# Eight input loads whose DRAM block holds the rows of partitions p, p + 16, p + 32 and so on side by side

## The chip, the cores and the metric

One Trainium2 chip, all 8 of its cores, one launch. The metric is the device time of the slowest core in microseconds (us). Cores 0 to 3 are on one die, cores 4 to 7 on the other. MB and GB/s are decimal; KB in the profile's list of DMA issues is 1024 bytes.

## The reference

The input is 512 samples of 30 fields with 128 float32 values each, and a 128 x 128 matrix W for each of the 435 pairs of fields (i < j):

```python
v_i = feature_emb[:, idx_i]
v_j = feature_emb[:, idx_j]
proj = jnp.einsum('bpd,ped->bpe', v_i, W)
return proj * v_j
```

So each pair is one 128 x 128 by 128 x 512 product (in the kernel's orientation), multiplied by the other field element by element. The output is 435 results of 128 x 512 float32.

## The kernel before, in words

The pairs are split over the cores without communication: each core has 54 whole pairs and a half one, works on 13 fields, and reads its weights and fields from a DRAM tensor of its own, `in_dram`, which the host lays out. Everything stays float32, and every input and every result has its own place in SBUF, so nothing is overwritten except the eight PSUM banks.

**Loads.** `LOADS` lists eight loads. Load k brings the weights of its steps (1, 2, 3, 3, 9, 11, 13 and 12 steps, the last load with the half pair's matrix too) and one or two fields. The host writes load k as one block of DRAM, 128 rows one after the other, and the row of partition p holds all that this load brings to partition p: 2.5 KB in load 0, 5 KB in load 1, 3.5 KB in loads 2 and 3, 8.5 KB in load 4, 9.5 KB in load 5, and 10.5 KB in loads 6 and 7. SyncE (SP) issues the eight loads back to back from line 154, waits for nothing, and each load has its own semaphore `loaded[k]`, awaited at 16. The array `inputs` in SBUF has the same columns as the blocks.

**Steps.** TensorE (lines 182 to 185) does step t when the load that brings its weight is there, and when the bank of step t - 8 has been multiplied. A float32 matmul shows in the trace as two weight loads and two matmuls. VectorE (lines 198 to 203) multiplies the bank by the other field into `results`. Which columns a step reads comes from a table of 56 words, loaded by ScalarE's queue (line 158), as one row on one partition.

**Stores.** ScalarE issues 13 stores of four steps each (1 MiB, rows of 8 KB) and a last one of two and a half steps (rows of 5 KB), line 168. It issues none before `loaded[5]` is complete (line 162, `STORES_AFTER = 5`), then each as soon as its steps are multiplied. Each store's block of `out_dram` also holds 128 rows in order of p.

Six warm-up matmuls on zeros (line 175) run before the first load lands. The change touches the load loop of `build` and the host's loop that lays the blocks out in `kernel`. The slices, the semaphores, the table and the stores are as they are here.

Of the kernel before, what the change touches and what calls it, by code (L numbers as in the profile page):

```python
# [12 lines left out]
DIM = 128  # L13
# [44 lines left out]
STEPS = sum(n for _, n in LOADS)  # L58
STORES = (4,) * 13 + (2,)
STORES_AFTER = 5  # L60

WARM_UP = 6

# [49 lines left out]
def build(nc, in_dram, table_dram, out_dram):  # L113
    with ExitStack() as ctx:  # L114
# [21 lines left out]
        def words(engine, first):  # L136

            _, got = nc.values_load_multi_w_load_instructions(
                table[0:1, first:first + WORDS], engines=(engine,), min_val=0, max_val=(INPUT_COLS << 16) - 1,
                skip_runtime_bounds_check_because=IN_RANGE)  # L140
            return list(got)
# [7 lines left out]
        @block.sync  # L149
        def _(sp):  # L150
            for k in range(len(LOADS)):
                a, b = LOAD_COL[k], LOAD_END[k]
                block_of = in_dram[DIM * a:DIM * b].rearrange("(p c) -> p c", p=DIM)
                sp.dma_start(inputs[:, a:b], block_of).then_inc(loaded[k], 16)

        @block.scalar
        def _(act):
            act.dma_start(table[:, :], table_dram[:, :]).then_inc(table_loaded, 16)

            act.wait_ge(loaded[STORES_AFTER], 16)
            for g in range(len(STORES)):
# [102 lines left out]
```

## Time and profile before

| | |
|---|---|
| median of 3 runs | 68.57 us (68.36 to 68.82) |
| the profiled execution's own time | 68.25 us |
| its span, slowest core (6) | 66.5 us |
| spans of all cores | 65.2 to 66.5 us |
| DMA bytes per core | 7.01 MB read, 14.29 MB written |

The span runs from the first to the last instruction of a core; the profiled execution's own time is 1.75 us longer than it. In the profile a stretch's DMA share is the mean busy share of the core's 16 DMA engines, and GB/s is what they moved together. Queue q1 is SyncE's (the loads), queue q10 is ScalarE's (the table and the stores). PE is TensorE's matmul, PEld its weight load, DVE is VectorE.

### The profile page before, as it was taken

The page shows a single profiled execution, that of the slowest core. Times are in us where ns is not written, and L with a number is a line of the kernel's source. Part 1 is how long each engine was busy: PE and PEld are TensorE (multiplying, and loading weights), DVE is VectorE, ACT ScalarE, POOL GpSimd, SP SyncE. Part 2 cuts the span into 40 slices and gives each one's busy share as a digit, 9 for nine tenths or more (in the row PEclk, how much of TensorE's full clock was granted, in tenths as well). Part 3 has the DMA queues.
Part 4 walks back from the last instruction along what each step waited for, and adds up shares of the span by engine and source line. Part 5 has one row for each costly group of instructions (what it writes and reads, how often), then busy time and mean ns, then how long its engine had stood idle before and what let it go on. Part 6 is the DMA issues. An engine that isn't in the chain of part 4 may idle for free.

```text
span 66.5 us, 532 instructions; the slowest of 8 cores (65.2 to 66.5 us)
## 1 busy us (share of the span) xinstructions
PE 52.8 (79%) x122; PEld 24.2 (36%) x122; DVE 37.7 (57%) x56; POOL 0.2 (0%) x4
## 2 busy tenths in 40 slices
PE   3959999999999999999999999999999990000000
PEld 3931433444444444444444444444444430000000
DVE  0000434888878777877877788887877784000000
POOL 1000000000000000000000000000000000000000
PEclk9999999999999999999999999999999999955555
DMA  0999999999999999999999999999999999999930
GB/s 0 190 329 232 247 324 304 331 314 348 346 337 324 378 437 416 414 419 345 340 350 380 360 340 345 360 340 360 355 360 335 360 340 345 350 355 346 316 149 12
DMA packets 3172, 21.33 MB, mean 321 GB/s; under 512 B 354, under 2 KB 354, under 8 KB 994
## 3 DMA queue, kind: packets, MB, share of 16 engines
q10 hardware_dynamic: 2018, 14.29, 60.1%
q1 hardware_dynamic: 1152, 7.01, 33.6%
q8 instruction: 1, 0.02, 0.1%
q14 instruction: 1, 0.01, 0.0%
HBM read 7.01 MB, written 14.29 MB: 320 GB/s over the span
## 4 chain that ended last, share of the span: by engine, by line
PE 68%; DMA 6%; DVE 6%; DVEq 2%; issue 1%
PE projections L184 68%; DMA inputs<-in_dram 6%; DVE results L202 6%; DVEq L202 1%; DVEq L114 1%; DVEq L206 0%
## 5 line engine op out<-in xcount | busy, mean ns | idle before, releaser
L184 PE MATMUL projections<-inputs 128*128 x108 | 49.4, 619 | 0.9 <-DMA inputs<-in_dram 0.8
L202 DVE TENSOR_TENSOR results<-projections,inputs 128x512 f32<-128x512 f32 x54 | 37.2, 691 | 16.9 <-PE projections L184 13.4
L184 PEld LDWEIGHTS projections<-inputs 128*128 128x128 f32 x108 | 21.2, 199 | 28.6 <-issue 28.6
L175 PE MATMUL projections<-zeros 128*128 128x128 f32 x12 | 2.9, 434 | 1.0 <-DVE zeros L193 1.0
L175 PEld LDWEIGHTS projections<-zeros 128*128 128x128 f32 x12 | 2.6, 329 | 1.0 <-DVE zeros L193 1.0
L193 DVE MEMSET zeros<- 128x128 f32 x1 | 0.2, 165 | 0.8 <-PEq L245 0.8
L188 PE MATMUL projections<-inputs 128*128 x2 | 0.6, 379 | 0.0
L188 PEld LDWEIGHTS projections<-inputs 128*128 128x128 f32 x2 | 0.4, 190 | 0.5 <-issue 0.5
L206 DVE TENSOR_TENSOR results<-projections,inputs 128x256 f32<-128x256 f32 x1 | 0.4, 415 | 0.0
L245 POOL MEMSET const-bfloat16-1.0<- 128x1 bf16 x1 | 0.1, 102 | 0.0
L245 POOL MEMSET const-uint8-127<- 128x1 uint8 x1 | 0.1, 101 | 0.0
L245 POOL MEMSET const-float32-0.0<- 128x1 f32 x1 | 0.1, 99 | 0.2 <-issue 0.2
L245 POOL MEMSET const-float32-1.0<- 128x1 f32 x1 | 0.1, 98 | 0.0
## 6 DMA issues: line engine op xcount, KB each, us to landing
out_dram<-results ACTq DMA_DIRECT2D x13, 1024.0 KB, 12.9
inputs<-in_dram SPq DMA_DIRECT2D x2, 1344.0 KB, 20.7
inputs<-in_dram SPq DMA_DIRECT2D x1, 1216.0 KB, 14.9
inputs<-in_dram SPq DMA_DIRECT2D x1, 1088.0 KB, 12.6
inputs<-in_dram SPq DMA_DIRECT2D x2, 448.0 KB, 7.8
inputs<-in_dram SPq DMA_DIRECT2D x1, 640.0 KB, 5.7
out_dram<-results ACTq DMA_DIRECT2D x1, 640.0 KB, 10.5
inputs<-in_dram SPq DMA_DIRECT2D x1, 320.0 KB, 3.8
```

Of the source, the lines that this page charges most:

```text
L114: with ExitStack() as ctx:
L175: pe.matmul(bank(BANKS - 1)[:, 0:DIM], zeros[:, :], zeros[:, :], start=True, stop=True)
L184: pe.matmul(bank(t), weight(t), column(word, t, BATCH), start=True, stop=True).then_inc(projected, 1)
L188: pe.matmul(bank(STEPS)[:, 0:HALF], weight(STEPS), column(word, STEPS, HALF), start=True, stop=True).then_inc(projected, 1)
L193: dve.memset(zeros[:, :], 0.0).then_inc(warm_up_zeroed, 1)
L202: dve.tensor_tensor(results[:, t * BATCH:(t + 1) * BATCH], bank(t), column(word, t, BATCH), ALU.mult).then_inc(multiplied, 1)
L206: dve.tensor_tensor(results[:, STEPS * BATCH:RESULT_COLS], bank(STEPS)[:, 0:HALF], column(word, STEPS, HALF), ALU.mult).then_inc(multiplie ...
L245: nc = bacc.Bacc("TRN2", target_bir_lowering=False, num_devices=CORES)
```

## The change

The host writes the rows of a block in another order: for e from 0 to 15 the eight rows of the partitions e, e + 16, ..., e + 112. The load's source view puts them back in order of the partition: its outermost dimension is now r, of size 8 with a step of one row, the next is e, of size 16 with a step of eight rows, and the last is the row. Before, it was 128 rows in order. The destination is the same slice of `inputs`, the bytes and the values that arrive in each partition are the same, and so are the eight issues and what waits for them. `ENGINES` is a name for the number 16 and sets nothing else.

```diff
+ENGINES = 16
...
                 a, b = LOAD_COL[k], LOAD_END[k]
-                block_of = in_dram[DIM * a:DIM * b].rearrange("(p c) -> p c", p=DIM)
+
+                block_of = in_dram[DIM * a:DIM * b].rearrange("(e r c) -> r e c", e=ENGINES, r=DIM // ENGINES)
                 sp.dma_start(inputs[:, a:b], block_of).then_inc(loaded[k], 16)
...
-            blocks.append(np.concatenate(parts, axis=1).reshape(-1))
+            rows = np.concatenate(parts, axis=1).reshape(DIM // ENGINES, ENGINES, -1)
+            blocks.append(rows.transpose(1, 0, 2).reshape(-1))
```

## Rows read from the trace of the kernel before

**Rows 1.** The cores: span and mean granted clock of four, and of the dies.

```profile
core 2: 66.4 us, clock 0.920
core 3: 65.2 us, clock 0.932
...
core 6: 66.5 us, clock 0.936
core 7: 65.8 us, clock 0.966
die 0 (median of its cores): 66.0 us, clock 0.943
die 1 (median of its cores): 65.9 us, clock 0.932
```

**Rows 2.** The page's 40 slices of 1.66 us, core 6.

```profile
PE   3959999999999999999999999999999990000000
...
DMA  0999999999999999999999999999999999999930
GB/s 0 190 329 232 247 324 304 331 314 348 346 337 324 378 437 416 414 419 345 340 350 380 360 340 345 360 340 360 355 360 335 360 340 345 350 355 346 316 149 12
```

**Rows 3.** Stretches of core 6: length, busy us by engine, clock, DMA share, GB/s.

```profile
1.50:18.30 16.80, 15.86 (x37) 7.80 (x37) 7.60 (x11) 0.00 (x0) 1.00 0.99 293
18.30:28.00 9.70, 9.70 (x24) 4.22 (x23) 7.60 (x13) 0.00 (x0) 1.00 0.98 384
28.00:55.00 27.00, 26.74 (x64) 11.74 (x62) 21.86 (x32) 0.00 (x0) 1.00 1.01 356
55.00:64.00 9.00, 0.00 (x0) 0.00 (x0) 0.51 (x2) 0.00 (x0) 0.66 0.96 330
64.00:66.50 2.50, 0.00 (x0) 0.00 (x0) 0.00 (x0) 0.00 (x0) 0.50 0.08 33
```

**Rows 4.** The page's DMA issues: count, KB each, median us from issue to landing.

```profile
out_dram<-results ACTq DMA_DIRECT2D x13, 1024.0 KB, 12.9
inputs<-in_dram SPq DMA_DIRECT2D x2, 1344.0 KB, 20.7
inputs<-in_dram SPq DMA_DIRECT2D x1, 1216.0 KB, 14.9
...
inputs<-in_dram SPq DMA_DIRECT2D x1, 640.0 KB, 5.7
...
inputs<-in_dram SPq DMA_DIRECT2D x1, 320.0 KB, 3.8
```

**Rows 5.** Who waited for whom, core 6: us in total, times, longest.

```profile
DVE results L202 <- PE projections L184: 13.4, 27, 6.2
...
PE projections L184 <- DMA inputs<-in_dram: 0.8, 1, 0.8
```

**Rows 6.** The chain that ended last, in order of time: start, us, what.

```profile
0.73 3.84 DMA inputs<-in_dram
...
4.80 2.07 PE projections L184 x2
...
6.98 43.05 PE projections L184 x96
```

**Rows 7.** The page's packets of the whole span, by size and by queue.

```profile
DMA packets 3172, 21.33 MB, mean 321 GB/s; under 512 B 354, under 2 KB 354, under 8 KB 994
...
q10 hardware_dynamic: 2018, 14.29, 60.1%
q1 hardware_dynamic: 1152, 7.01, 33.6%
```

**Rows 8.** ScalarE's queue from 0 to 18 us: packets, MB, share.

```profile
q10 hardware_dynamic: 2, 0.00, 0.0%
```

**Rows 9.** Shorter stretches of core 6: two of loads alone, one mixed, one of stores.

```profile
2.00:10.00 8.00, 7.06 (x16) 3.65 (x15) 1.37 (x2) 0.00 (x0) 1.00 1.01 271
10.00:18.00 8.00, 8.00 (x19) 3.46 (x19) 5.93 (x10) 0.00 (x0) 1.00 0.99 328
22.00:28.00 6.00, 6.00 (x16) 2.65 (x15) 4.70 (x8) 0.00 (x0) 1.00 1.00 413
30.00:60.00 30.00, 24.74 (x59) 10.83 (x57) 20.71 (x31) 0.00 (x0) 0.97 1.01 350
```

**Rows 10.** ScalarE's DMA issues in the timeline: first four, the last one.

```profile
18.26 4.67 ACTq L168 DMA_DIRECT2D out_dram<-results  x4
...
55.54 0.34 ACTq L168 DMA_DIRECT2D out_dram<-results  x1
```

## The prediction, made before the changed kernel ran

> **What bounds the kernel now.** I read the cores first [rows 1]: all eight spans lie between 65.2 and 66.5 us and the dies agree, so core 6 can stand for all. Then the slices [rows 2]: TensorE is at 9 tenths up to slice 33 and then has nothing to do for seven slices, while the DMA row stays at 9 tenths from slice 2 to slice 38. What ends the span is the 16 DMA engines, which are never idle; TensorE is done 11 us earlier. The chain of waits follows TensorE's matmuls through most of the span, and that misleads here: it shows what released the last store, not what that store queued behind. The stretches say where the bytes go [rows 3]: from 1.5 to 18.3 us loads alone, at 293 GB/s (4.92 MB); to 28 us the rest of the loads beside the first stores, 384 GB/s; to 64 us stores alone, 356 and then 330 GB/s. These products with the last 0.08 MB give the 21.3 MB of the two queues. The last store is issued at 55.54 us [rows 10] and the span ends 11 us later; a 1 MiB store takes 12.9 us to land [rows 4], although the bytes alone need about 3 us at 350 GB/s: ten of those are queue.
>
> So a microsecond of DMA work is a microsecond of span, and TensorE has about 10 us of slack against the queue. It waits for a load only once, 0.8 us [rows 5].
>
> **What the change adds and removes, as instructions.** None. SP still issues eight loads, of the same bytes and row lengths, and the engines do the same 110 + 12 matmuls and 55 products. Two things differ: which rows are neighbours in DRAM, and the shape that the load hands to the DMA machinery: 8 x 16 x row instead of 128 x row on the source side, 128 x row still on the destination side.
>
> **How many DMA engines a load runs on.** This is the step on which the forecast hangs. The packet counts show how a transfer is divided [rows 7]. SP's queue has 1152 packets for eight loads, 144 each: 128 rows and 16 more. ScalarE's has 2018: the 14 stores at 144 make 2016, which leaves 2 for the table, and indeed up to 18 us, before any store, that queue shows exactly 2 packets [rows 8]. A transfer of 128 rows thus has 16 closing packets, and the table, whose outermost size is 1, has one row and one closing packet. The short packets agree: 22 transfers x 16, plus 2, are the 354 under 512 bytes. I read the closing packets as one for each engine that took part, and the number of engines as bounded by the outermost size of the transfer's two views. With the source's outermost size at 8, a load can be dealt to 8 engines only. The rows show the counts for outermost sizes of 1 and 128, none for a source of 8 against a destination of 128, so 8 is a choice between two readings: 8 (the smaller side decides) or 16 (the destination, or the rows as a whole, decides).
>
> The Trainium skill, DMA: Bandwidth & Descriptors, section "Why a DMA increments its semaphore by 16 and not by 1", says that the engine count is the largest number up to 16 that divides the slowest dimension of both access patterns as the instruction carries them, and that these are the lowest-numbered engines. By that rule the changed loads have 8 and the sum below holds; the counts of 16 and 1 in this trace agree with it.
>
> **The sum if the loads use 8 engines.** The stores still use all 16. The eight busy engines then carry all the loads and half the stores: 7.01 / 8 + 14.29 / 16 = 0.876 + 0.893 = 1.769 MB each. Before, each carried 21.3 / 16 = 1.331 MB. The other eight carry 0.893 MB and finish early. The end goes by the eight, as a store has landed only with its slowest share. In three stretches like those of before, per loaded engine:
>
> - Loads alone. The first store waits for load 5; before, 4.92 MB had moved by then [rows 3], which is 0.615 MB per engine of eight. The unknown is the rate of one engine once the other eight are silent. Lower bound: the rate per engine of before, 293 / 16 = 18.3 GB/s (what limits it is the engine itself). Upper: what an engine is seen to do when reads and writes mix, 413 / 16 = 25.8 [rows 9] (what limits it is shared, and halving the engines frees it). Loads alone ran at 271 and 328 GB/s in two stretches [rows 9], both at a DMA share near 1, so the engines were occupied but waiting on something. I take the middle, 22: 28.0 us (bounds 33.6 and 23.8).
> - The rest of the loads beside stores. 2.09 MB of loads are 0.261 MB per engine. If the queues are served packet by packet, a store row of 8 KB goes with a load row of 10.5 KB, so 0.199 MB of stores pass beside them. 0.460 MB at the mixed rate, 25.8: 17.8 us (at 21.9 it is 21.0).
> - Stores alone: 0.893 - 0.199 = 0.694 MB. Lower bound 350 / 16 = 21.9 GB/s [rows 9], upper again 25.8. I take 24, since the other eight engines run dry after TensorE's end: 28.9 us (bounds 31.7 and 26.9).
>
> Together 74.7 us. Before the first bytes lie 1.5 us, and after the last full stretch some 2 us of draining [rows 3], which gives a span of 78.2 us. The profiled execution's own time was 1.75 us above its span, so 79.95 us; that execution is 0.3 us below the median shown, inside the spread of the runs. I say 80.0 us. With all low rates it is 33.6 + 52.7 + 3.5 + 1.75 = 91.5 us, with all at 25.8 it is 73.8 us. The highest slice of all, 437 GB/s [rows 2], is 27.3 per engine: 1.769 MB take 64.8 us, and even that gives 70.0 us, 1.5 us above the median. So with 8 engines it is slower at any rate that the trace shows.
>
> The Trainium skill, HBM Reference, section "Specifications (TRN2)", says that a core streaming alone gets about 425 GB/s and that two sharing a stack get about 358 each. By its upper figure (26.6 per engine) the same sum would be an estimated 71.8 us. The load stretch here, 293 GB/s with all cores running, stays below both.
>
> **What TensorE does meanwhile.** It becomes late, which the queue hides. At 8 x 22 = 176 GB/s load 4 (3.02 MB up to its end) is there near 20 us and load 5 between 26 and 29 us. Steps run at 43.05 / 48 = 0.90 us [rows 6]. Step 9 waits for load 4 and step 18 starts at about 28 us; TensorE ends near 28 + 36.5 x 0.90 = 61 us, 6 to 7 us later than before, against a queue that ends at 78. The stores start at 26 to 29 instead of 18.3 us [rows 10], with four or more ready. The eight loaded engines have a backlog from then on. If that cover were gone, the time would go by 61 + 1 + the 3.6 us of one store and so below 68 us. The longer waits early may also keep the granted clock low for a while; 10 us of slack cover it.
>
> **Rivals.** (1) No change in the way of working: the loads still run on 16 engines, and a row's place in its block makes no difference, since each row is one packet of 2.5 to 10.5 KB in either layout. For it: the rows alone don't decide which side counts. Against it: the table's single closing packet. Time 68.5 us, within 1% of before.
>
> (2) Faster: the loads keep 16 engines, each finds its rows in one piece of memory, and reads get quicker. The place is the first stretch, where loads alone make 293 GB/s though the same engines do 413 in the mixed stretch [rows 3, 9], so there is room. At 413 the 4.92 MB need 11.9 instead of 16.8 us, and the stores, which a backlog always follows, end up to 4.9 us sooner: at best 63.6 us, with half of it 66.1. It decides if the stretch rises above about 305 GB/s (0.7 us, 1%). Against it: it needs 16 engines, and the rows of several KB are long beside any gain at their ends.
>
> (3) Slower with 16 engines: the 16 rows read at one time now lie eight rows apart and hinder one another. The lowest slice within the loads is 232 GB/s [rows 2]; at that the stretch needs 21.2 us, 4.4 more, so 72.9 us. Nothing in the profile speaks for it, since before too the rows lay at equal distances.
>
> **How the numbers follow.** 8 engines: 0.84, with 80.0 us as the time and 71 to 91 us as its range. Rival 1: 0.10. Rival 2: 0.04. Rival 3: 0.02. The range of the likeliest case with rival 3 holds a little over 8 in 10, so 71 to 91 us is the range given. A difference of 1% is about what a measurement of this kernel can tell from none. Faster by over 1%: 0.04; within: 0.10; slower: 0.86.
>
> **What would show it.** SP's queue with 8 x (128 + 8) = 1088 packets and 290 under 512 bytes in all; with 16 engines it stays 1152 and 354. A DMA share near 0.5 while loads run alone, at 146 to 206 GB/s; a share of 1 while loads and stores mix; and a share near 0.5 again at the end. First store at 26 to 29 us, TensorE waiting for loads 1, 4 and 5, its end near 61 us. If q1 has 1152 packets, the prediction is wrong at its first step; if it has 1088 and the time is outside 71 to 91 us, an engine's rate was mis-sized.

## The result: 95.3 us, 40% slower, and beyond the forecast range

| | before | after |
|---|---|---|
| median | 68.54 us (68.19 to 69.73, 7 runs) | 95.33 us (94.55 to 95.81, 7 runs) |
| ratio | | 1.396 [1.388, 1.403] |
| profiled execution, its span | 68.25, 66.5 us | 95.36, 93.6 us |

The forecast was 80.0 us with 71 to 91 as its range: the direction is right, the size is not. The profiled execution's time lies among the other six. Its granted clock was lower than before (0.858 and 0.882 in the medians of the dies, where it was 0.943 and 0.932); in the PEclk row below, the clock of TensorE in tenths, it falls in or after slices in which TensorE had nothing to do.

The page of the kernel after, core 6, its 40 slices (2.34 us each), packets and queues, the lines that answer to [rows 2, 7]:

```profile
PE   5753299690009999399990399999999970000000
...
PEclk9999999999855699999999759999999999555555
DMA  0555455545555445499999999999999979655541
GB/s 8 150 134 123 117 130 124 139 100 115 119 117 112 100 108 125 110 282 331 348 352 322 341 385 358 355 401 365 354 340 322 382 329 420 287 214 214 217 207 59
DMA packets 3108, 21.33 MB, mean 228 GB/s; under 512 B 290, under 2 KB 290, under 8 KB 930
...
q1 hardware_dynamic: 1088, 7.01, 28.8%
```

The packets come first: 1088 is 8 x (128 + 8), and 290 short ones are 8 x 8 + 14 x 16 + 2. Each load closes with 8 packets where it had 16 [rows 7]. The DMA row says the same in another way: for the first 17 slices, in which only loads run, the mean share of 16 engines is 0.5; in the last slices, in which the eight work off their half of the stores, it is 0.5 again. The surprise stands in the GB/s row: two halves of the same share, but 100 to 150 GB/s in the first and 207 to 217 in the last. The same number of busy engines reads here at little over half of the rate at which it writes.

The stretches of the same kernel and core (length, busy us by engine, clock, DMA share, GB/s), answering to [rows 3]:

```profile
1.50:39.30 37.80, 23.78 (x48) 10.21 (x47) 12.46 (x18) 0.00 (x0) 0.91 0.50 117
39.30:53.00 13.70, 9.70 (x22) 4.10 (x22) 7.52 (x11) 0.00 (x0) 0.98 0.99 322
53.00:75.00 22.00, 21.97 (x48) 9.84 (x49) 15.57 (x23) 0.00 (x0) 0.93 0.99 362
75.00:82.00 7.00, 1.63 (x5) 0.57 (x3) 2.07 (x4) 0.00 (x0) 0.85 0.82 343
82.00:91.50 9.50, 0.00 (x0) 0.00 (x0) 0.00 (x0) 0.00 (x0) 0.50 0.50 212
```

Loads alone take 37.8 us at 117 GB/s, 14.6 GB/s for each of eight engines, where 16 engines took 16.8 us at 18.3 each. In the last full stretch the eight do 212 / 8 = 26.5 each. What TensorE waited for (us in total, times, longest), answering to [rows 5], and its restarts in the chain that ended last (start us, us), to [rows 6]:

```profile
PE projections L186 <- DMA inputs<-in_dram: 18.0, 6, 7.0
```

```profile
4.74 48.13 DMA inputs<-in_dram
...
53.03 22.33 PE projections L186 x48
```

TensorE's waits for loads grew from 0.8 to 18.0 us; it ends near 76 us, and the span ends 17 us later, so the queue is still what ends last.

### The profile page after: what moved, and what is told of

The parts are those of the page before. It is cut to its first block, busy times and chain, and to the rows that moved or that the text cites. A ratio compares the mean times of both kernels' runs of the same rounds, so it can differ in the third digit from the quotient of the medians.

```text
span 93.6 us, 532 instructions; the slowest of 8 cores (80.5 to 93.6 us)
## 1 busy us (share of the span) xinstructions
PE 57.5 (61%) x122; PEld 25.2 (27%) x122; DVE 37.8 (40%) x56; POOL 0.2 (0%) x4
## 3 DMA queue, kind: packets, MB, share of 16 engines
q1 hardware_dynamic: 1088, 7.01, 28.8%
## 4 chain that ended last, share of the span: by engine, by line
DMA 51%; PE 24%; SPq 4%; DVE 1%; issue 1%; DVEq 1%
DMA inputs<-in_dram 51%; PE projections L186 24%; SPq L156 4%; DVE results L204 1%; DVEq L115 1%; DVEq L204 0%; DVEq L208 0%
## 5 line engine op out<-in xcount | busy, mean ns | idle before, releaser
L186 PE MATMUL projections<-inputs 128*128 x108 | 54.2, 660 | 18.0 <-DMA inputs<-in_dram 18.0
L186 PEld LDWEIGHTS projections<-inputs 128*128 128x128 f32 x108 | 22.2, 212 | 49.5 <-issue 49.5
L190 PE MATMUL projections<-inputs 128*128 x2 | 0.6, 379 | 0.0
L190 PEld LDWEIGHTS projections<-inputs 128*128 128x128 f32 x2 | 0.4, 190 | 0.5 <-issue 0.5
## 6 DMA issues: line engine op xcount, KB each, us to landing
out_dram<-results ACTq DMA_DIRECT2D x13, 1024.0 KB, 14.6
```

Of the source, the lines that this page charges most:

```text
L186: pe.matmul(bank(t), weight(t), column(word, t, BATCH), start=True, stop=True).then_inc(projected, 1)
L190: pe.matmul(bank(STEPS)[:, 0:HALF], weight(STEPS), column(word, STEPS, HALF), start=True, stop=True).then_inc(projected, 1)
```

## The experiments

The packet counts settled the first step of the prediction at once. Open was why one engine reads at 14.6 GB/s, less than the lowest rate that I had allowed. My first theories were the interleaved order of the rows, the memory that cores share, and a limit of the engine. None of the three held: one_after took away the shared memory, e5_pad16 the order, and e8_quarter32 the limit of the engine. A diff below shows the edit of the load; the host's matching change of the blocks is left out of it.

**e1_pad8: natural order, still 8 engines.** Host and view put the rows back in order, in 8 groups of 16 with a 512-byte gap after each, so that the groups don't merge into one dimension. (`first` is where the block starts, `n` the length of a group, `PAD` 128 floats.)

```diff
-in_dram[DIM * a:DIM * b].rearrange("(e r c) -> r e c", e=ENGINES, r=DIM // ENGINES)
+in_dram[first:first + DIM // ENGINES * (n + PAD)].rearrange(
+    "(r x) -> r x", r=DIM // ENGINES)[:, 0:n].rearrange("r (e c) -> r e c", e=ENGINES)
```

> Rows back in order of the partition, but groups of 16 rows are kept apart by a gap of 512 bytes, so the source's outermost dimension is still 8. If the count of engines is the cause and the order of rows is innocent: q1 has 1088 packets, loads alone run at 110 to 130 GB/s on most cores, 93 to 97 us. If the interleaved rows are what makes each engine read at 15 GB/s instead of 18 or more: 1088 packets but loads alone at 150 to 200 GB/s and 78 to 87 us. If the gap does not keep the dimension at 8: 1152 packets and 68 to 69 us.

Measured: 94.35 us, 1.374 [1.363, 1.385]; packets as after the change, and in the stretch of loads alone:

```profile
1.50:37.50 36.00, 24.07 (x48) 10.52 (x47) 11.54 (x17) 0.00 (x0) 0.91 0.50 124
```

So the order of the rows, what the change is about in words, is nearly innocent: it is worth some 2% at most. The view with an outermost size of 8 does the rest.

**e2_perm16: interleaved rows, 16 engines.** Partitions p, p + 8, p + 16 and so on side by side, so that the outermost size is 16.

```diff
-.rearrange("(e r c) -> r e c", e=ENGINES, r=DIM // ENGINES)
+.rearrange("(e r c) -> r e c", e=DIM // ENGINES, r=ENGINES)
```

> The block again holds scattered rows side by side (p, p + 8, p + 16 and so on, 16 of them), but the source's outermost dimension is 16. If only the count of engines matters: 1152 packets, loads alone at 290 GB/s, 68 to 69 us. If the scattered order costs by itself: 1152 packets, loads alone at 200 to 260 GB/s and 70 to 75 us.

Measured: 76.75 us, 1.121 [1.112, 1.130], 1152 packets. Loads alone:

```profile
10.00:25.30 15.30, 13.41 (x29) 5.53 (x28) 8.93 (x13) 0.00 (x0) 1.00 1.03 229
```

Sixteen engines are back, yet each reads at 229 / 16 = 14.3 GB/s, as slowly as the eight did. By what was expected the rate pointed to the scattered order, though the time is above the 70 to 75 us that went with it. e5_pad16 took this reading back.

**one_after: the changed kernel on one core.** The launch has one core, and the work of the other seven is left out.

```diff
-r = run_bass_kernel_spmd(nc, in_maps, core_ids=list(range(CORES)))
+r = run_bass_kernel_spmd(nc, in_maps[:1], core_ids=list(range(1)))
```

> The changed kernel launched on one core alone; the other cores' work is left out, and core 0's results are repeated for them. If the 15 GB/s per engine come from other cores that use the same memory: 8 engines at 24 to 27 GB/s, loads alone at 190 to 215 GB/s, span 68 to 74 us. If it is the engine's own limit for reads: loads alone at 115 to 130 GB/s as with 8 cores, span 88 to 93 us.

Measured: 93.95 us (one run). Loads alone:

```profile
1.50:39.60 38.10, 23.92 (x48) 10.29 (x47) 12.45 (x18) 0.00 (x0) 0.91 0.50 116
```

With seven cores silent it is the same 116 GB/s. Whatever halves the rate lies within the core. This is what was expected of a limit of the engine itself, a reading that e8_quarter32 took back.

**e3_stores_after_1: stores allowed earlier.**

```diff
-STORES_AFTER = 5
+STORES_AFTER = 1
```

> The changed kernel with the stores allowed from load 1 on instead of load 5. If the time of the changed kernel is the eight loaded engines reading alone at 15 GB/s and working faster when reads and writes mix: the first store near 15 us instead of 39, 80 to 88 us. If the eight engines are limited in reads whatever passes beside them (the loads then take as long and the stores only add to them): 93 to 98 us.

Measured: 86.72 us, 1.263 [1.253, 1.274]. The first store was issued at 17.8 us, and the slow stretch of loads alone shrank from 37.8 to 16.2 us, with 126 GB/s in it; what followed had stores in it:

```profile
1.50:17.70 16.20, 11.05 (x23) 5.30 (x23) 2.77 (x4) 0.00 (x0) 1.00 0.49 126
17.70:60.00 42.30, 31.78 (x61) 13.08 (x60) 20.09 (x30) 0.00 (x0) 0.80 0.72 265
```

So some 8.6 us of the loss came from reading alone for so long, and stores could fill that time. But what was expected for this time, that the engines work faster when reads and writes mix, is not what the load queue shows. Its packets, MB and share of 16 engines from 17.8 to 62 us:

```profile
q1 hardware_dynamic: 520, 4.96, 33.3%
```

That is 4.96 MB in 44.2 us, 112 GB/s, no more than the 126 of the loads alone, and in the changed kernel the loads end at about the same time, 63.5 us. The stores ran beside the loads without slowing them, and the loads were no faster for it.

**The theory that was left.** After these, the loads can be slow by something inside the core that depends on which partitions the engines write at one time.
**e5_pad16: natural order, 16 groups of 8.** As e1_pad8, with 16 groups. No row is interleaved.

```diff
+in_dram[first:first + ENGINES * (n + PAD)].rearrange(
+    "(r x) -> r x", r=ENGINES)[:, 0:n].rearrange("r (e c) -> r e c", e=DIM // ENGINES)
```

> Rows in order of the partition, in 16 groups of 8 with a gap of 512 bytes between groups: 16 engines, a view of three dimensions, no interleaved rows. If the interleaved order made the loads slow in e2_perm16: loads alone at 290 GB/s and 68 to 69.5 us. If it is the three-dimensional view, by another dealing of partitions to engines or in itself: loads alone at 220 to 240 GB/s and 75 to 78 us, as e2_perm16.

Measured: 76.21 us, 1.101 [1.095, 1.106], and loads alone at

```profile
10.00:23.10 13.10, 13.10 (x27) 5.69 (x26) 8.16 (x12) 0.00 (x0) 0.82 1.04 234
```

The same as e2_perm16 to within some 2%: not the order, the view.

**e6_rowpad: a gap after every row, view of two dimensions.**

```diff
+in_dram[first:first + DIM * (b - a + PAD)].rearrange("(p x) -> p x", p=DIM)[:, 0:b - a]
```

> A gap of 512 bytes after every row, so the block is no longer one piece of memory, but the view keeps two dimensions of 128 and the row. If the gaps or the broken contiguity cost: loads alone below 270 GB/s and over 70 us. If only the shape of the view counts: loads alone near 290 GB/s and 68 to 69.5 us, with 1152 packets.

Measured: 69.87 us, 1.009 [1.004, 1.014], 1152 packets. Loads alone:

```profile
1.50:19.20 17.70, 15.98 (x39) 7.83 (x39) 8.16 (x12) 0.00 (x0) 1.00 0.98 272
```

272 is between the two expectations, and so is the time, 0.9% above before. Gaps, and a block that is no longer one piece, don't explain 230 or 117 GB/s.

**e7_half64 and e8_quarter32: 8 engines, by the theory with and without two on a port.** Each load becomes two transfers of 64 partitions, or four of 32, each with an outermost size of 8 on the source side. The semaphores are awaited at 32 and 64. The load queues' packets, 16 x (64 + 8) = 1152 and 32 x (32 + 8) = 1280, say 8 engines for both.

```diff
+for q in range(PIECES):
+    first = DIM * a + q * PIECE * (b - a)
+    block_of = in_dram[first:first + PIECE * (b - a)].rearrange(
+        "(e r c) -> r e c", e=PIECE // GROUPS, r=GROUPS)
+    sp.dma_start(inputs[q * PIECE:(q + 1) * PIECE, a:b], block_of).then_inc(loaded[k], 16)
```

> Each load in two transfers of 64 partitions with an outermost dimension of 8, so 8 engines with 8 neighbouring partitions each. 
e7_half64 measured 91.78 us, but its runs spread from 87.98 to 94.36 and no interval came of them. The slowest core's loads alone ran as after the change:

```profile
1.50:37.00 35.50, 24.23 (x47) 10.74 (x47) 11.03 (x16) 0.00 (x0) 0.86 0.50 125
```

The rate is in the 110 to 130 expected, the time on the whole a little below the 92 to 98. Other cores of that execution were faster and reached up to 218 GB/s in a slice. Core 3 of the changed kernel did likewise: 169 GB/s over its loads alone, span 80.5 us, with the same share of the engines.

```profile
1.50:29.70 28.20, 19.45 (x46) 9.29 (x46) 10.82 (x16) 0.00 (x0) 0.88 0.49 169
```

e8_quarter32 measured 83.01 us, 1.200 [1.195, 1.206]. Its stretches from 10 to 18 and from 18.3 to 28.7 us, loads alone in both:

```profile
10.00:18.00 8.00, 6.35 (x9) 2.76 (x10) 2.69 (x4) 0.00 (x0) 1.00 0.48 178
...
18.30:28.70 10.40, 8.97 (x22) 3.75 (x21) 7.01 (x11) 0.00 (x0) 1.00 0.50 206
```

Same three-dimensional view, same 8 engines, same interleaved kind of order, same share of 0.50: 206 GB/s, 25.8 per engine, where after the change it is 14.6. From 18.3 to 28 us, loads alone on all cores of both runs, the eight cores of e8_quarter32 do 205 to 216 GB/s and those of e7_half64 118 to 195. The transfers are also smaller and more; e11_half64_plain below has that too and got slower. What is left is the set of partitions that the eight write at one time. A view of three dimensions is not slow in itself. The early part is slower: up to 7 us the share is below 0.4, while SyncE issues its 32 transfers at about 0.67 us each, up to 24 us. Why it is still 178 from 10 to 18 us, at a share of 0.48, is open.

```profile
0.74 24.05 SPq L161 DMA_DIRECT2D inputs<-in_dram  x32
```

**e11_half64_plain: the plain view, but 64 partitions at a time.** The kernel before, each load in two transfers, two dimensions, the block in one piece.

```diff
-block_of = in_dram[DIM * a:DIM * b].rearrange("(p c) -> p c", p=DIM)
-sp.dma_start(inputs[:, a:b], block_of).then_inc(loaded[k], 16)
+for q in range(PIECES):
+    first = DIM * a + q * PIECE * (b - a)
+    block_of = in_dram[first:first + PIECE * (b - a)].rearrange("(p c) -> p c", p=PIECE)
+    sp.dma_start(inputs[q * PIECE:(q + 1) * PIECE, a:b], block_of).then_inc(loaded[k], 16)
```

> The kernel before, with each load in two transfers of 64 partitions, the view in its plain form of two dimensions and the block in one piece: 16 engines with 4 partitions each. Theory of the shared port: 64 partitions reach half of SBUF's inlets, so two engines share one whatever the shape of the view: loads alone at 210 to 245 GB/s, 73 to 78 us. Theory that only a view of three dimensions is slow: loads alone near 290 GB/s and 68.5 to 70 us.

Measured: 76.91 us, 1.116 [1.109, 1.123]. Loads alone:

```profile
10.00:25.00 15.00, 14.19 (x28) 6.17 (x29) 9.47 (x14) 0.00 (x0) 1.00 1.03 230
```

The same 230 GB/s as e2_perm16 and e5_pad16, now with the view of before; the load queue's 16 x (64 + 16) = 1280 packets say 16 engines. This run needs no assumption on how a view is dealt: by the map in the Trainium skill, SBUF — State Buffer, section "Door 1: The DMA port swizzle (why [64,N] ≈ [32,N])", 64 neighbouring partitions lie behind 8 of the 16 ports. Theory of the shared port: as expected. "Only a view of three dimensions is slow": refuted.

**one_before and one_pad16: on one core.** The edit is that of one_after, on the kernel before and on e5_pad16; again the work of the other seven cores is left out.

> The kernel before on one core alone; the other cores' work is left out, and core 0's results are repeated for them. If the 18.3 GB/s per engine of its loads come from other cores' traffic: loads alone at 380 to 430 GB/s. If from the core itself: 290 GB/s as with eight cores.

> e5_pad16 on one core alone; the other cores' work is left out, and core 0's results are repeated for them. Theory of the shared port, which lies within the core: loads alone still at 220 to 240 GB/s, and the distance to one_before widens. If the memory that two cores share sets it: over 300 GB/s.

Measured, one run each: 60.72 and 69.08 us. Loads alone, first one_before, then one_pad16:

```profile
1.50:13.00 11.50, 10.28 (x26) 5.59 (x26) 3.59 (x6) 0.00 (x0) 1.00 0.99 397
```

```profile
10.00:23.00 13.00, 13.00 (x30) 5.57 (x29) 9.68 (x14) 0.00 (x0) 0.95 1.03 227
```

The kernel before speeds up from 293 to 397 GB/s when it is alone; what held it was shared with other cores. The sixteen-group view stays at 227 with the other cores silent, and so has another limit, in the core.

**e9_before_stores_after_4: the kernel before, stores one load earlier.** This was a try at something faster, from the mixed stretch's 413 GB/s [rows 9].

```diff
-STORES_AFTER = 5
+STORES_AFTER = 4
```

> The kernel before with its stores allowed from load 4 on instead of load 5, since reads beside writes moved 413 GB/s where reads alone moved 293. If that gain outweighs the loads' delay: 67 to 68.2 us. If the stores only take from the loads what they gain: 68.5 to 70 us.

Measured: 69.6 us, 1.004 [0.999, 1.008], no difference. The first store went out at 15.5 instead of 18.3 us in the profiled execution, and the time is as expected if the stores only take from the loads what they gain.

## Why the prediction was right and where it was wrong

**The number of engines: right.** Eight closing packets per load, the share of 0.5 in both places, 1088 and 290 packets. The table's single closing packet [rows 8] was the sign to go by. For an outermost size of 8 on one side and 128 on the other the 1088 packets agree with the number of engines by the rule of the Trainium skill, DMA: Bandwidth & Descriptors, section "Why a DMA increments its semaphore by 16 and not by 1".

**The rate of a loaded engine when loads run alone: wrong, and most of the miss.** The term was 28.0 us, with 33.6 as its upper bound; it measured 37.8, at 14.6 GB/s per engine where the forecast took 22. It would have missed by more with the right bytes: I took the 4.92 MB that had moved before by the time of the first store, but the first store waits only for load 5, and 37.8 us at 117 GB/s are 4.42 MB, 0.553 per engine, for which 22 GB/s give 25.1 us. The step that failed is the lower bound on the rate, "the rate per engine of before, 293 / 16 = 18.3 GB/s (what limits it is the engine itself)". It took for granted that fewer engines cannot make one engine slower. But the shape does two things at once: it halves the engines, and it changes which partitions they fill side by side. The half that I knew would have given nearly my forecast: e8_quarter32, with 8 engines and by the theory no two on a port, takes 83.0 us, inside the 71 to 91, and from 18.3 us on reads at 25.8 GB/s per engine, which was my upper bound. So an engine can read faster than 18.3 when less competes with it, as I thought possible (on one core alone, one_before, it is 397 / 16 = 24.8). The remaining 12.3 us to 95.3 go with the set of partitions, and what the slow start costs e8_quarter32 comes on top of them.

**The loads beside stores: wrong for the same reason.** The term was 17.8 us, at the mixed rate of before, 25.8 GB/s per engine. It measured 24.2: the loads end at 63.5 us. The load queue of core 6 (packets, MB, share of 16 engines) from 39.3 to 46, from 46 to 53, from 53 to 60, and from 39.3 to 63.5 us:

```profile
q1 hardware_dynamic: 64, 0.69, 46.9%
...
q1 hardware_dynamic: 76, 0.73, 29.9%
...
q1 hardware_dynamic: 75, 0.81, 29.2%
...
q1 hardware_dynamic: 251, 2.58, 33.6%
```

In the first of these the loads occupy 7.5 of their eight engines on the mean, in the third 4.7, yet they move 103 and 116 GB/s; alone, with all eight, they moved 117. An engine reads faster when fewer of the eight read at one time (24.8 against 13.7 GB/s), and the sum stays near 110. That fits a shared port, which one engine has to itself while the other stores; the port itself is not shown. The limit is thus one on the loads together, not on each engine, and the stores beside them don't lift it, as in e3_stores_after_1. The sum had no such term. Nor did a packet of each queue go in turn, as the forecast supposed: up to 46 us the loaded engines gave the loads nearly all of their time.

**Stores alone: right, with a rate chosen between two bounds.** The term was 28.9 us, and from 63.5 us to the draining, some 1.5 us before the end, it measured 28.6. The bytes agree by an estimate: the loaded engines had a third of 24.2 us for stores before that, some 0.18 MB each at the 22.6 GB/s per busy engine of the store queue there, which leaves 0.71 MB (forecast 0.694) at 25 GB/s (forecast 24). Together: 9.8 us in the first stretch and 6.4 in the second, less 0.3 in the third, make 15.9, against 15.4 us between the forecast span of 78.2 and the measured 93.6; the difference is in the stretches' edges.

**TensorE: the reasoning held, the times moved with the loads.** First store 39.3 us (forecast 26 to 29), end near 76 (forecast 61), queue end 17 us later (forecast 17; both ends moved by 15). The cover that was claimed was there.

**The rivals.** The first two fell with the packet count. The third, rows that hinder one another in DRAM, was tried with 16 engines, where it was posed: e2_perm16 against e5_pad16 leaves it some 2% (1.121 and 1.101), and e1_pad8 against the changed kernel the same (1.374 and 1.396). The kernels of each pair ran in different sessions, each against its own runs of the kernel before. It is real at most at that size, and not what the 12% or the 40% are made of.

**What is shown and what is argued.** Shown: the limit depends on which partitions a transfer fills together (e7_half64 against e8_quarter32, the kernel before against e11_half64_plain), it holds for the loads together (the load queue beside stores), it lies in the core (one_after, one_pad16), and neither the order of the rows, nor gaps, nor three dimensions make it. Argued: that the limit is that of ports; that a view with an outermost size of 8 or 16 against 128 is dealt in blocks, since no row names an engine's partitions; and that engines which drift out of step with their neighbours explain cores such as core 3 of the changed kernel with 169 GB/s. The drift is open, and with it the spread of e7_half64, whose cores run from 118 to 195 GB/s.

## What to carry to other kernels

The outermost size of a load's views is a performance parameter: 8 against 128 cost 37 to 40% here and 16 against 128 some 10 to 12%, though it had all 16 engines. Keep it at 128 on both sides, without a reordering such as (e r c) -> r e c in front of it, and don't split the partitions into halves (e11_half64_plain, 12%). Count the closing packets in the profile (packets less rows, divided by transfers) to see how many engines a transfer has. A busy share of DMA engines doesn't say that they move data at their rate: divide GB/s by the busy engines and compare stretches. When bounding the effect of fewer engines, ask what else the same shape decides, here which partitions are filled at one time.

## What the runs showed of the hardware that was not expected

- Sixteen engines with a DMA share of 1 load at only 227 to 234 GB/s under two different shapes, 16 groups of 8 partitions (e2_perm16, e5_pad16, one_pad16) and halves of 64 (e11_half64_plain); eight with a share of 0.5 at 116 to 125 (e1_pad8, one_after, the slowest core of e7_half64). With 32 partitions at a time eight do 206 (e8_quarter32), and 212 when they write DRAM.
- SyncE's issue of a load became longer with the three-dimensional view: 439 ns median before, 597 ns after, as these lines of line 154 before and line 156 after show (minimum, median and maximum in ns; first and last start in us).

```profile
L154 SPq DMA_DIRECT2D inputs<-in_dram x8: 372/439/739, 0.7 to 4.5; - x8
```

```profile
L156 SPq DMA_DIRECT2D inputs<-in_dram x8: 596/597/2879, 0.7 to 5.4; - x8
```

- One core alone runs the kernel before in 60.7 us, 8 us less than with all eight; its loads gain a third of their rate, so the 18.3 GB/s per engine of before were held down by the other cores' traffic.
